# Gated delta-rule layer on eight cores: the two sequences' heads paired on separate blocks of TensorE, and the norm scale moved to the copy of the turned output

### Which function is being tuned?

```python
# attention: 16 key heads, 32 value heads of 128; T = 128 positions, D = 256
qkvz = hidden_states @ W_qkvz
q, k, v, z = jnp.split(qkvz, ...)
b_gate, a = jnp.split(hidden_states @ W_ba, 2, axis=-1)
mixed = _causal_conv_silu(jnp.concatenate([q, k, v], axis=-1), conv_weight)   # 4 taps
q, k, v = jnp.split(mixed, ...)
beta = jax.nn.sigmoid(b_gate)
g = -jnp.exp(A_log) * jax.nn.softplus(a + dt_bias)
q = _l2norm(q) * K ** (-0.5)
k = _l2norm(k)
def step(S, xs):                          # _gated_delta_rule, over the positions
    q_t, k_t, v_t, g_t, beta_t = xs
    S = S * jnp.exp(g_t)[..., None, None]
    pred = jnp.einsum('bhk,bhkv->bhv', k_t, S)
    delta = (v_t - pred) * beta_t[..., None]
    S = S + jnp.einsum('bhk,bhv->bhkv', k_t, delta)
    return (S, jnp.einsum('bhk,bhkv->bhv', q_t, S))
x = o * jax.nn.silu(zg)
x = x * jax.lax.rsqrt(jnp.mean(x * x, axis=-1, keepdims=True) + EPS) * (1.0 + norm_weight)
attn = x.reshape(b_, t_, VALUE_DIM) @ W_out
# the layer
x = _layernorm(x + attn)
x = _layernorm(x + cross_attention(x, ctx, mask))
x = _layernorm(x + bitlinear_feed_forward(x, w1, w2, w3))
```

### What was edited?

The quarters (blocks of 32 positions) of the second sequence are stored in reversed order along the rows of its matrices: the silu writes k and v of that sequence reversed, the products of k with k read one side back in natural order, and AT is written with its columns reversed too. Its blocks of each merge then lie in other rows and columns of TensorE's array than those of the first sequence: (source, target) quarters 0 to 1 and 2 to 3 for the first, 3 to 2 and 1 to 0 for the second, and top to low against low to top in the 64-row stage. Their results share PSUM columns, so X32 and X64 shrink to half the columns, on all partitions. Copies and turns that took both sequences in one instruction are split by sequence: set_u64 and set_t32 have two instructions for one, set_t16 four for three; merge32 and merge64 are changed as x32 and x64 are. The first matmul loop in the diff below that writes bank[2] is that of beta, ahead of the steps. The scale by (1 + norm_weight), which GpSimd multiplied into wo, is taken as the scale of ScalarE's copy of the turned output.

```diff
-                pool.tensor_tensor(diag[:], ident[:]...to_broadcast([P, HB, T]), beta[:, a.it]..., ALU.mult)
+                pool.tensor_tensor(diag[:]..., eyes[:]...to_broadcast([P, G, NB, T]), beta[:, a.it]..., ALU.mult)
-            def scale_w_out(b):
-                pool.wait_ge(wo_ready[b.par], 16 * (b.turn + 1))
-                pool.wait_ge(chain, 6)
-                pool.tensor_tensor(wo[b.par][:], wo[b.par][:], scale_v[:, 0:1]..., ALU.mult).then_inc(wo_scaled, 1)
...
+        STEP32 = ((0, 0, 1), (0, 2, 3), (1, 3, 2), (1, 1, 0))
+        TOP, LOW = slice(0, 2 * Q), slice(2 * Q, T)
+        STEP64 = ((0, TOP, LOW), (1, LOW, TOP))
...
             def x32(b):
-                for i in range(HB):
-                    for q in (0, 2):
-                        rows, low = slice(q * Q, (q + 1) * Q), slice((q + 1) * Q, (q + 2) * Q)
-                        last = nc.tensor.matmul(x_bank(b)[low, i * Q:(i + 1) * Q], AT[b.par][rows, i, low], T64[rows, i, 0:Q],
-                                                start=True, stop=True)
+                for g in range(G):
+                    for seq, q, l in STEP32:
+                        rows, low, i = quarter(q), quarter(l), g * NB + seq
+                        last = nc.tensor.matmul(x_bank(b)[low, g * Q:(g + 1) * Q], AT[b.par][rows, i, low],
+                                                T64[rows, i, at_col(q):at_col(q) + Q], start=True, stop=True)
...
             def x64(b):
-                for i in range(HB):
-                    last = nc.tensor.matmul(x_bank(b)[LOW, i * 2 * Q:(i + 1) * 2 * Q], AT[b.par][TOP, i, LOW], T64[TOP, i, :],
-                                            start=True, stop=True)
+                for g in range(G):
+                    for seq, rows, low in STEP64:
+                        i = g * NB + seq
+                        last = nc.tensor.matmul(x_bank(b)[low, g * 2 * Q:(g + 1) * 2 * Q], AT[b.par][rows, i, low], T64[rows, i, :],
+                                                start=True, stop=True)
...
             def out_proj(c, n):
-                pe.wait_ge(wo_scaled, c.it + 1)
+                pe.wait_ge(wo_ready[c.par], 16 * (c.turn + 1))
...
             for b in range(NB):
-                for k in range(DC):
-                    last = nc.tensor.matmul(bank[2][:, b * HV:(b + 1) * HV], xT[:, k, b * T:(b + 1) * T], ...)
+                for q in range(1 if b == 0 else NQ):
+                    rows, cols = (slice(0, P), slice(0, T)) if b == 0 else (quarter(NQ - 1 - q), slice(T + q * Q, T + (q + 1) * Q))
+                    for k in range(DC):
+                        last = nc.tensor.matmul(bank[2][rows, b * HV:(b + 1) * HV], xT[:, k, cols], ...)
...
             def silu(f, j):
-                nc.scalar.activation(mixed[:, j, :], conv[:, j, :], ACT.Silu).then_inc(silu_done, 1)
+                if j == 1:
+                    nc.scalar.activation(mixed[:, j, :], conv[:, j, :], ACT.Silu).then_inc(silu_done, 1)
+                    return
+                to, src = (w[:, j, :].rearrange("p (i b t) -> p b i t", i=KH, b=NB) for w in (mixed, conv))
+                nc.scalar.activation(to[:, 0], src[:, 0], ACT.Silu)
+                to, src = (w[:, 1].rearrange("p i (q t) -> p i q t", t=Q) for w in (to, src))
+                nc.scalar.activation(to[:, :, ::-1, :], src, ACT.Silu).then_inc(silu_done, 1)
...
             def copy_out(c):
-                    nc.scalar.activation(xgT[:, n]..., out_bank(c, n)[:], ACT.Copy).then_inc(xgt_copied, 1)
+                    nc.scalar.activation(xgT[:, n]..., out_bank(c, n)[:], ACT.Copy, scale=scale_v[:, 0:1]).then_inc(xgt_copied, 1)
...
             def set_u32(b):
-                for q in (0, 2):
-                    last = nc.scalar.activation(U[b.par][rows, :, low], units(bank[7][rows], Q), ACT.Copy)
+                for seq, q, l in STEP32:
+                    last = nc.scalar.activation(of_seq(U[b.par][quarter(q), :, quarter(l)], seq), pairs(bank[7][quarter(q)], Q), ACT.Copy)
...
             def scores(f, i):
                 for kb in range(G):
+                    if i == 0 and kb % NB == 1:
+                        for h in range(2):
+                            last = dve.scalar_tensor_tensor(out=in_rows(to[:, h], 1), in0=decays[:, h]..., scalar=inv_ssk[:, kb:kb + 1],
+                                                            in1=dots[:, h]..., op0=ALU.mult, op1=ALU.mult)
...
             def set_x32(b):
-                dve.tensor_scalar(X32[:], units(x_bank(b), Q), -1.0, None, ALU.mult).then_inc(xm_done, 1)
+                dve.tensor_scalar(X32[:], pairs(x_bank(b), Q), -1.0, None, ALU.mult).then_inc(xm_done, 1)
             def set_x64(b):
-                dve.tensor_scalar(X64[2 * Q:T], units(x_bank(b)[2 * Q:T], 2 * Q), -1.0, None, ALU.mult).then_inc(xm_done, 1)
+                dve.tensor_scalar(X64[:], pairs(x_bank(b), 2 * Q), -1.0, None, ALU.mult).then_inc(xm_done, 1)
...
```

More of the change, by code:

```diff
@@ L63, in __init__ @@
         self.bank = [top.enter_context(nc.psum_tensor(f"bank{i}", [P, 512], F32)) for i in range(8)]
-        self.ident = sb("ident", [P, P])
+        self.eyes = sb("eyes", [P, d.NB, P])
+        self.ident = self.eyes[:, 0, :]
         self.w1T, self.w3T = sb("w1T", [P, d.DC, d.F], BF16), sb("w3T", [P, d.DC, d.F], BF16)
@@ L91, in attention @@
         d.NB, d.T, d.D, d.HV, d.HK, d.F, d.TAPS, d.KH, d.DC, d.TOK, d.FC, d.KD, d.VD, d.FR, d.VH, d.G, d.HB, d.GT, d.STEPS)
[L92 removed]
+    bank, ident, eyes = m.bank, m.ident, m.eyes
     BASE = 16
@@ L164, in attention @@
         L16 = sb("L16", [P, HB, Q])
-        X32 = sb("X32", [P, HB, Q])
-        X64 = sb("X64", [P, HB, 2 * Q])
+        X32 = sb("X32", [P, G, Q])
+        X64 = sb("X64", [P, G, 2 * Q])
         in_low = sb("in_low", [P, NQ])
@@ L189, in attention @@
             [sem(f"{n}{p}") for p in range(2)] for n in ("kq_ready", "vz_ready", "wo_ready", "eg_ready"))
[L190 to L193, removed]
+        (tails, consts, eg_opened, ones_done, zeroed, masked, halves, eye_done, diag_done, own_done, blk_done, inv_open, inv_step, v_done, ul_set) = (sem(n) for n in (
+             "tails consts eg_opened ones_done zeroed masked halves eye_done diag_done own_done blk_done inv_open inv_step v_done ul_set").split())
         (xt_done, taps_turned, eg_spread, beta_done, a_done, sum_open, wsum_done, wt_done, proj_done, z1_proj, kk_done, kq_done, qt_done,
@@ L212, in units, with pairs, of_seq, in_rows @@
             return mat[:, at:at + HB * n].rearrange("p (h n) -> p h n", n=n)
+        def pairs(mat, n):
+            return mat[:, 0:G * n].rearrange("p (g n) -> p g n", n=n)
+        def of_seq(mat, b):
+            return mat.rearrange("p (g b) t -> p b g t", b=NB)[:, b]
+        def in_rows(cols, b):
+            return cols if b == 0 else cols.rearrange("p (q t) -> p q t", t=Q)[:, ::-1, :]
+        def quarter(q):
+            return slice(q * Q, (q + 1) * Q)
+        STEP32 = ((0, 0, 1), (0, 2, 3), (1, 3, 2), (1, 1, 0))
+        TOP, LOW = slice(0, 2 * Q), slice(2 * Q, T)
+        STEP64 = ((0, TOP, LOW), (1, LOW, TOP))
+        def at_col(q):
+            return q % 2 * Q
         def out_bank(c, n):
@@ L322, in _ @@
         def _(pool):
-            pool.memset(ident[:], 0.0).then_inc(consts, 1)
+            pool.memset(eyes[:], 0.0).then_inc(consts, 1)
             pool.wait_ge(consts, 1)
@@ L331, in _ @@
             pool.wait_ge(consts, 2)
+            pool.tensor_copy(eyes[:, 1, :].rearrange("p (q t) -> p q t", t=Q), in_rows(ident[:], 1)).then_inc(consts, 1)
             pool.memset(in_low[:], -1.0).then_inc(masked, 1)
@@ L356, in spread_beta @@
                     pool.wait_ge(w_done, a.it)
-                pool.tensor_tensor(diag[:], ident[:].rearrange("p (a t) -> p a t", a=1).to_broadcast([P, HB, T]),
-                                   beta[:, a.it].rearrange("p h i b -> p (h i b)").rearrange("p (a t) -> p a t", t=1)
-                                   .to_broadcast([P, HB, T]), ALU.mult).then_inc(diag_done, 1)
-            def scale_w_out(b):
-                pool.wait_ge(wo_ready[b.par], 16 * (b.turn + 1))
-                pool.wait_ge(chain, 6)
-                pool.tensor_tensor(wo[b.par][:], wo[b.par][:], scale_v[:, 0:1].rearrange("p (a t) -> p a t", a=1)
-                                   .to_broadcast([P, VH, D]), ALU.mult).then_inc(wo_scaled, 1)
+                pool.wait_ge(consts, 3)
+                pool.tensor_tensor(diag[:].rearrange("p (g b) t -> p g b t", b=NB),
+                                   eyes[:].rearrange("p (a b) t -> p a b t", a=1).to_broadcast([P, G, NB, T]),
+                                   beta[:, a.it].rearrange("p h i (b t) -> p (h i) b t", t=1)
+                                   .to_broadcast([P, G, NB, T]), ALU.mult).then_inc(diag_done, 1)
             def mask_halves():
@@ L379, in own_blocks @@
                     pool.wait_ge(blk_done, f.it)
-                if f.it >= 2:
-                    pool.wait_ge(wo_scaled, f.it - 1)
                 for q in range(NQ):
```

(72 more changed lines are left out.)

2 lines of the change are left out of this document (removed).

### What does the profiler show before the change?

One profiled execution on the slowest core, in us unless ns is written; L12 is line 12 of the kernel. 1 busy time (PEld: TensorE's weight loads), 2 busy tenths in 40 slices (PEclk: granted clock), 3 DMA queues, 4 the chain that ended last, 5 costly groups with the idle time before them and its releaser, 6 DMA issues. The chain is left out here.

```text
span 310.3 us, 8561 instructions; the slowest of 8 cores (303.2 to 310.3 us)
## 1 busy us (share of the span) xinstructions
PE 278.1 (90%) x3112; PEld 225.6 (73%) x3112; DVE 228.6 (74%) x805; ACT 185.7 (60%) x519; POOL 174.4 (56%) x372
## 2 busy tenths in 40 slices
PE   7895887699999999999997999999998598998882
PEld 6685676488768777886895788778866497887761
DVE  0379678766997898889789968997898338524783
ACT  1441393846776675779578756966774418363533
POOL 7036771878297858776875978487857750000000
PEclk9798899959999999999999999999999959999999
DMA  6358004700354073308404430621001000000001
GB/s 151 111 109 224 13 1 115 229 2 0 89 186 162 3 216 107 113 12 265 159 4 111 165 108 0 210 90 47 2 0 55 16 4 3 0 0 2 0 2 34
DMA packets 20137, 24.20 MB, mean 78 GB/s; under 512 B 1696, under 2 KB 15680, under 8 KB 20096
## 3 DMA queue, kind: packets, MB, share of 16 engines
q1 hardware_dynamic: 19504, 23.47, 25.2%
q10 hardware_dynamic: 592, 0.20, 0.3%
HBM read 23.36 MB, written 0.29 MB: 76 GB/s over the span
## 5 line engine op out<-in xcount | busy, mean ns | idle before, releaser
L1045 DVE SCALAR_TENSOR_TENSOR conv<-bank,taps_w,conv 128x254 f32<-128x254 f32 (+2 forms) x192 | 76.8, 469 | 8.2 <-ACT conv L811 8.0
L469 PE MATMUL bank<-xT,w_in 128*128 128x256 f32 x256 | 66.0, 405 | 3.3 <-issue 1.6
L469 PEld LDWEIGHTS bank<-xT,w_in 128*128 128x128 f32 x256 | 49.2, 202 | 11.4 <-issue 4.5
L408 POOL TENSOR_TENSOR inv<-inv,prod 128x120 f32<-128x120 f32 (+14 forms) x120 | 46.1, 384 | 9.4
L384 POOL TENSOR_TENSOR own<-AT,half_of 32x256 f32<-32x256 f32 x32 | 28.7, 897 | 38.0 <-DVE AT L1090 29.4
L405 POOL TENSOR_TENSOR prod<-rowb,inv 128x120 f32<-128x120 f32 (+14 forms) x120 | 38.4, 320 | 16.8 <-DVE rowb L1108 0.2
L811 ACT ACTIVATE conv<-bank,taps_w 128x256 f32<-128x256 f32 x62 | 25.8, 467 | 19.1 <-PE bank L469 19.1
L654 PE MATMUL bank<-wo,xgT 128*128 128x256 f32 x128 | 30.2, 386 | 2.1 <-ACT xgT L879 2.1
L474 PE MATMUL bank<-w_in,xT 128*128 128x512 f32 x64 | 30.2, 594 | 0.0
L654 PEld LDWEIGHTS bank<-wo,xgT 128*128 128x128 f32 x128 | 23.5, 190 | 6.7 <-ACT xgT L879 3.8
L824 ACT ACTIVATE mixed<-conv 128x512 f32<-128x512 f32 x32 | 20.0, 626 | 9.0 <-DVE conv L1045 9.0
(11 more groups left out here) (201 smaller groups left out, 548.1 us busy)
## 6 DMA issues: line engine op xcount, KB each, us to landing
w_in<-L_attn_W_qkvz SPq DMA_DIRECT2D x16, 512.0 KB, 7.6
w_in<-L_attn_W_qkvz SPq DMA_DIRECT2D x16, 256.0 KB, 5.3
wo<-L_attn_W_out SPq DMA_DIRECT2D x8, 512.0 KB, 4.0
egb<-eg_scratch SPq DMA_DIRECT2D x14, 256.0 KB, 7.9
w2s<-L_ffn_w SPq DMA_DIRECT2D x1, 704.0 KB, 6.4
w1s<-L_ffn_w SPq DMA_DIRECT2D x1, 640.0 KB, 4.8
w3s<-L_ffn_w SPq DMA_DIRECT2D x1, 640.0 KB, 4.9
x_sb<-x SPq DMA_DIRECT2D x1, 256.0 KB, 3.1
```

The lines of the kernel that those rows point to most:

```text
L408: pool.tensor_tensor(inv[:, :, r + 1:BASE], inv[:, :, r + 1:BASE], pr, ALU.subtract).then_inc(inv_step, 1)
L469: last = nc.tensor.matmul(bank[j % 2][:, i * TOK:(i + 1) * TOK], w_in[f.par][:, k, tile_of(j, i), :], xT[:, k, :], start=(k == 0), stop=(k ...
L1045: dve.scalar_tensor_tensor(out=z[:, seqs, s:T], in0=y[:, seqs, 0:T - s], scalar=taps_w[:, TAPS - 1 - s, ch:ch + 1], in1=z[:, seqs, s:T], o ...
```

### How long did it take before?

| | |
|---|---|
| time, median of 3 runs | 310.48 us (307.75 to 311.68) |
| the profiled execution's own time | 312.01 us |
| its span, slowest core | 310.3 us (other cores 303.2 to 307.6) |
| TensorE, matmul | 278.1 us busy, 90% |
| TensorE, weight load | 225.6 us, 73% |
| VectorE | 228.6 us, 74% |
| ScalarE | 185.7 us, 60% |
| GpSimd | 174.4 us, 56%, all of it in the first three quarters or so |
| TensorE clock granted, mean | 0.965 of full on that core |

### Faster or slower?

Change in run time: +1.6%.

The changed kernel takes 314.35 us (313.98 to 316.75, 4 runs), the kernel before in the same runs 309.16 us. The ratio is 1.0155, 95% interval 1.0103 to 1.0207: slower by 1.6%, where 308.5 us and at most 311.8 were forecast. Runs in which one die was held at a lower clock are left out of all times and ratios, three of the five of experiment 5 among them.

The account below looks back on a forecast made before the run. The prediction took a loop of GpSimd and VectorE to set the middle steps' pace, TensorE almost full beside it. Its sum was 310.5 - 1.5 (first full step) - 1.0 (last chain) + 0.5 (start) = 308.5 us, range 304.8 to 311.8.

Parts of the forecast that it names:

- VectorE and GpSimd's loop sets the pace, and little of TensorE's gain lies on it: Middle steps: a GpSimd and VectorE loop sets 28.1 us a step; little of TensorE's some 1.5 us gain counts.
- 0.6 us for each 64-row stage, 0.4 for the 32-row ones: TensorE's merge products: two blocks at a time, about 0.6 us per 64-row stage instead of 1.14, about 0.4 per 32-row.
- AT in six instructions instead of four costs 0.1 us, which less contention with GpSimd returns: AT on the loop: two more instructions cost perhaps 0.1 us, returned by less contention with GpSimd.
- GpSimd's leg: Middle steps, AT done to V done: GpSimd works without a pause, 22.0 us of 28.1 a step.
- 1.5 us in the first full step: First full step, where V was ready long before its turn: a gain of about 1.5 us.
- 0.5 us for split silus and more beta products at the start: Start of the kernel: split silus and more beta products add 0.5 us.
- 1 us in the last chain: Last chain, where the solve stages follow one another: a gain of about 1 us.
- what the middle steps pay when TensorE is done sooner: Middle steps: the forecast sum has no term for them, only gains at the ends and 0.5 us at the start.
- strongest case for the other side: Whole kernel: ScalarE's and AT's fixed costs add 0.4 us a step in eight steps, end gains fail: 313.7 us.
- the 2 us that were to be gained: Whole kernel: 1.5 us in the first full step and 1.0 in the last chain, against 0.5 at the start.

Follow-up runs that it names:

- experiment 5: The changed kernel with the seventh step's loads, all of them, held back until the fifth step's first products (x16) are done: 309.53 and 309.91 us.

### Why was the prediction wrong?

**The main cause: faster products let a burst of loads start 1.5 us earlier, ahead of the fetch of TensorE's own program, and TensorE stood still behind it.** The loads of the seventh step (about 2 MB: w_in, the projection weights, and the decays) are issued as soon as the fifth step's last projection has freed the buffer. In the kernel before, this was 0.83 us after the fifth turn of V (VectorE's transpose of V, once in each step); with the faster products it is 0.65 us before it. On all eight cores TensorE then halts after 1722 recorded matmuls for 1.33 to 3.74 us while the DMA engines are full, and on seven of the eight its clock falls from 1.00 to 0.50, for some 3 us on four of them and some 7 us on three (a projection took 3.62 us instead of 1.89). The step takes 30.6 us instead of 28.4 (median core), up to 32.9, and the slowest core sets the time. With the same loads held back to 1.33 us after the turn the kernel took 309.5 and 309.9 us instead of 314.35; with the loads cut to 8 of 128 partitions it took 309.7 us, a ratio of 1.0003 (0.9967 to 1.0039) to the kernel before. So the early burst and the halt behind it account for the whole loss, about 4.6 us. That the start of the loads goes with TensorE's pace shows in one more kernel: with the norm scale put back on GpSimd the products stayed fast, but TensorE lost 1.3 to 1.7 us in an output projection at half the clock, the loads started 0.90 us after the turn, no core halted for more than 0.28 us, and the ratio to the kernel before was 1.0064 (1.002 to 1.0108).

That TensorE waits for its program rests on three findings. The halt follows the count of instructions and not the instruction: with six matmuls fewer ahead of it, it moved from the merge of the inverse into the projection, and nothing else is awaited. On all eight cores of each of the eight kernels traced, the next matmul starts 1.11 to 1.66 us after the end of the thirteenth 16 KB transfer of the profile's "instruction" queue. That transfer starts 1.60 to 2.99 us after the fifth turn before the change and 2.64 to 5.17 after it; with the loads held back it is 1.34 to 2.13, with them cut 1.34 to 1.83. And the queue fits TensorE's program: its 25 transfers over 3124 recorded matmuls are one for every 125, and the halts of over 0.6 us that the profile puts down to "issue" stand after 343, 720, 1096 and 1722 matmuls, 377, 376 and 626 apart, about 3, 3 and 5 times 125. That queue 8 is TensorE's is read from this fit; the profile names no engine for it.

The Trainium skill, "Runtime: NRT & Kernel Launch", section "Instruction fetch mechanics", says that each engine's sequencer draws its program in blocks of 16 KiB over a DMA queue of its own; the page's 25 transfers of 0.41 MB in all, 16 KB each, agree. The same section calls the crossing of a block mostly hidden; the 1.33 to 3.74 us here are the measured exception. When each block is asked for could not be read from the trace, so it stays open how much of the delay is time behind the burst in the queues, and how early a load must start to do harm.

**"VectorE and GpSimd's loop sets the pace, and little of TensorE's gain lies on it": right.** Steps that took 28.0 to 28.4 us took 28.6 to 29.0, though TensorE was 10.5 us less busy.

**"0.6 us for each 64-row stage, 0.4 for the 32-row ones": about right.** Measured for the blocks of both sequences taken on separate parts of the array: 0.68 us instead of 1.14 in a 64-row stage and 0.45 instead of 0.69 in a 32-row one. The Trainium skill, "TensorEngine Tiling (Array Packing)", section "Key Properties", says that different tiles of the array can load weights and multiply at the same time; the trace agrees.

**"AT in six instructions instead of four costs 0.1 us, which less contention with GpSimd returns": the term was mis-sized, its sign and its partner right.** AT, VectorE's product that forms the score matrix, took 1.90 us instead of 1.65, and put back into four instructions it made each step 0.24 us shorter (28.64 to 28.40). The return was bigger as well: without GpSimd's product over wo beside it, VectorE's small instruction ahead of the key norms fell from 0.42 to 0.15 us. The leg from turn to AT's end came out even, 6.36 us before and 6.34 after, and 6.61 with the product put back.

**What was left out of the loop: GpSimd's leg.** From the end of AT to V, the tile with the inverted blocks, it took 21.96 us before and 22.60 after in the fifth step. The pieces that can be read are 0.12 us in the own blocks, 0.43 us of idle time between two instructions of the inverse, present in no other middle step and on every core looked at, and the instruction that stands beside VectorE's scan, 2.35 us instead of 2.12 to 2.17. Together with the other steps this is about 2 us over the six steps. Why the leg grew stays open.

**"1.5 us in the first full step": about right.** The stretch from the end of the second AT to the second turn went from 23.0 to 21.7 us (median core). Before the change the cores spread from 21.2 to 24.9 us, so its size is not firm.

**"0.5 us for split silus and more beta products at the start": not seen.** The first AT ended at 24.4 us before and at 24.1 us after (median core), with 2.6 and 3.4 us between the first core and the last.

**"1 us in the last chain": not there.** After the last step, from the start of the first 32-row product to the start of the solve, the chain takes 7.35 us instead of 7.58 on one and the same core number: the four stages save 1.4 us (2 x 0.46 and 2 x 0.24), and the copies and turns split by sequence take 0.7 us of it back, U32 1.10 instead of 0.75 us, U64 0.76 instead of 0.59, the turn of U32 0.62 instead of 0.43; the rest went into waits on that chain that were not taken apart.

**The step that failed: what the middle steps pay when TensorE is done sooner was put at nothing.** The prediction argued that little of TensorE's gain lies on the loop and took the six middle steps as unchanged. It did not ask what a faster engine off the loop lets start sooner. The loads then started 1.5 us earlier, and that cost about 4.6 us of kernel time; the fifth-to-sixth step alone went from 28.4 to 30.6 us on the median core and to 32.9 on the slowest. Its strongest case for the other side, 313.7 us, looked for ScalarE's and AT's fixed costs on the loop and never at the loads; the time came out near it for another reason.

Without the halt the changed kernel is level with the one before (1.0003). That is inside the range, though above the 308.5 us forecast: of the 2 us that were to be gained, the middle steps took back about as much, and the last chain gave nothing.

### What carries over to other kernels?

An engine that is off the critical loop still decides when buffers come free. Before making it faster, write down which loads its last reader releases, and what else needs the DMA engines in the 10 us that follow, the engines' own programs included. A halt of TensorE that the profile puts down to "issue", at one count of instructions on all cores, beside full DMA engines, is the sign; a transfer of the "instruction" queue that ends 1.1 to 1.7 us before TensorE goes on is the thing to look for in the packets. Holding the burst back by one semaphore is a cheap test, and here it gave the loss back (309.5 and 309.9 us instead of 314.35).

When a matrix stage is packed tighter, count the copies around it again: two small copies for one large one cost 0.17 to 0.35 us more here, half of what the products saved in the last chain.

### What did the runs show of the hardware?

- A halt of TensorE with no wait in its program, after exactly 1722 recorded matmuls in every kernel that halts there, whatever instruction stood there. It is 1.3 to 4.1 us long on all cores, or all but one, only where the full burst of loads began before the turn; elsewhere it is under 0.8 us but for one core with 1.64. TensorE goes on 1.11 to 1.66 us after the end of a 16 KB transfer of the instruction queue.
- Shorter halts of the same kind stand after 343 matmuls (up to 1.79 us on three cores of the kernel before and two of the changed one), 1.31 to 1.59 us after the end of such a transfer.
- What a halt costs its step goes with its length and with how long the clock stays low afterwards. In the changed kernel, against 28.65 us without a halt: 1.33 us, with no fall of the clock, left the step at 28.2; 1.54 to 2.42 us, with some 3 us at 0.50, made it 29.7 to 30.6; 3.23 to 3.74 us, with some 7 us at 0.50, made it 32.8 to 32.9. With six matmuls fewer ahead, halts of 2.66 us on three cores gave 30.7 us with the shorter fall and 32.1 and 32.2 with the longer one.
- After TensorE had waited 1.57 us for VectorE in the kernel with the norm scale on GpSimd, its clock fell to 0.50 and 16 matmuls of the output projection took 5.02 to 5.41 us instead of 3.72.
- Products of 64 x 64 from upper to lower and lower to upper rows, alternating and with results in one PSUM bank, run at 0.68 us for 16 against 1.14 when all used the same block.
- A VectorE instruction of 8 elements a row took 0.42 us beside a GpSimd product of 1024 and 0.15 us without it.
